# A gated recurrence and the stages around it put into one region, on one Trainium2 core

## The chip, the core and the metric

The kernel runs on one core of one Trainium2 chip. The metric is the device time of one execution in microseconds (us), taken as the median of several runs. Less is better.

## What is computed

The program is a tower of four layers on a hidden state `h` of 64 sequences (`B`) by 32 positions (`T`) by 128 features (`D`); each layer has an attention part and a second part. The change touches the second part of layer 0, a gated recurrence over the 32 positions with a state of 256 values, and the norm and the attention of layer 1 that follow it:

```python
h = h + _L0_ffn_ref(_layernorm(h), ...)
    xz, xr, xc = x @ Wuz.T + buz, x @ Wur.T + bur, x @ Wu.T + bu
    def step(h, inp):
        xz_t, xr_t, xc_t = inp
        z = jax.nn.sigmoid(xz_t + h @ Wwz.T + bwz)
        r = jax.nn.sigmoid(xr_t + h @ Wwr.T + bwr)
        c = jnp.tanh(xc_t + h * r @ Ww.T + bw)
        h_new = z * h + (1.0 - z) * c
        return (h_new, h_new)
    out = jax.nn.sigmoid(jnp.einsum('tbh,dh->btd', hs, Wo) + bo)
h = h + _L1_attn_ref(_layernorm(h), ...)
```

Layer 1's attention makes q, k and v for three window widths, with 8 heads, and sums the three results through one matrix.

## The kernel before

Features lie on the 128 partitions and the 2048 tokens (64 sequences by 32 positions) on the free axis, cut into four chunks of 512 columns (`CH`, `NCH`). The program is a list of stages (`STAGES`). In each stage the four engines run lists of instructions written out by hand; a step is ordered against another engine's by a semaphore that counts that engine's finished steps (`did`, `after`), and nearly every instruction of VectorE and ScalarE also waits for the one before it on its own engine (`last`). Between stages all engines meet (`meet` and `lead`, lines 366 to 379): each drains, reports, and waits until SyncE lets it go.

The part that the change touches has eight stages or rounds of a loop:

- `gru_norm`: mean and variance by matmuls with a constant matrix, the reciprocal root on ScalarE as Ln and Exp (L449, L451), and the product on VectorE (L472) into `xa`. At its end TensorE runs four matmuls whose result nobody reads (`stay_warm`, L545).
- `gru_input`, two rounds: the terms of x for the gates z, r and c of all positions, 24 matmuls in all (L555), read out with their biases by VectorE (L1196) and ScalarE (L1210) into `gx`, in the order of positions.
- `gru_start` clears the first state.
- `gru`: the 32 steps of the recurrence. A gate's sum for both halves of the state (2 by 64 columns) lies in one bank of PSUM. The x term is added by one matmul with the identity (L1230); the state's part is 16 matmuls of 32 output partitions each (L1237), so 48 for the three gates. ScalarE applies Sigmoid (L1258); c is made as 2 * sigmoid(2a) - 1. VectorE makes h * r (L1265), then z * h, 1 - z and their difference (L1269 to L1273), and when c is there the new state (L1276, L1280), which it copies into `hs` (L1282).
- `gru_output`, two rounds: ScalarE and VectorE copy the states into the order of sequences (L1293, L1306), TensorE multiplies by `g_o` (L555), ScalarE applies Sigmoid (L1297), and VectorE adds to `h` (L1310).
- `l1_norm`: the same norm again, with its own four unread matmuls.
- `l1_attention`: TensorE first folds two weight matrices (L1390, L1392), then works through twelve items (four chunks by three widths); q of the first item is the first matmul of L555 there. ScalarE reads q (L821) and writes four masked copies of k (L834).

A step of the trace's matmul rows counts twice what the program says: each float32 matmul shows as two records.

## Time and profile before

| what | value |
| --- | --- |
| median of 3 runs | 1236.28 us |
| lowest, highest | 1233.22, 1237.52 us |
| profiled execution, its time | 1234.78 us |
| profiled execution, its span | 1232.9 us |
| mean granted clock of TensorE | 0.914 of full |
| busy: TensorE, VectorE, ScalarE, GpSimd | 78%, 54%, 40%, 14% of the span |

The span runs from the first to the last instruction; the execution's time has 1.9 us around it. Busy shares are means over stages with different limits, so the rows further down take the touched stretch, 293.9 to 474 us, by itself.

### The profile page before, as it was taken

How to read it: one execution, taken by the hardware profiler on the slowest of the kernel's cores; microseconds unless marked ns; L12 is line 12 of the kernel's file. 1: busy time of each engine (PE TensorE's matmuls, PEld its weight loads, DVE VectorE, ACT ScalarE, POOL GpSimd, SP SyncE). 2: the span in 40 equal slices, each digit the busy share in tenths (PEclk: the TensorE clock that was granted, in tenths of full speed). 3: DMA queues.
4: the chain of work that ended last, by engine and by line, in shares of the span. 5: the costliest groups of instructions: out<-in, count | busy, mean ns of one | idle time of the engine just before them, and what ended most of it. 6: DMA issues, size and time to landing. Idle time of an engine off the chain costs nothing.

```text
span 1232.9 us, 34584 instructions
## 1 busy us (share of the span) xinstructions
PE 956.0 (78%) x15156; PEld 562.0 (46%) x15156; DVE 662.0 (54%) x1142; ACT 495.4 (40%) x756; POOL 177.1 (14%) x133
## 2 busy tenths in 40 slices
PE   0198988947888867897889997655898989669777
PEld 0034444434466633554557995213444444333444
DVE  7233544543555535887572223555577675633763
ACT  0063633413522236776543441335223333325743
POOL 6500000000000000212062216400001110100220
PEclk9998998977999979899789999866899999969899
DMA  8150000000000000000522751100000000000001
GB/s 362 34 215 3 3 3 3 3 3 2 1 5 4 5 1 1 4 3 3 201 71 81 215 166 54 37 1 0 1 2 2 2 2 2 2 1 1 2 2 35
DMA packets 24708, 47.33 MB, mean 38 GB/s; under 512 B 2288, under 2 KB 19056, under 8 KB 22896
## 3 DMA queue, kind: packets, MB, share of 16 engines
q1 hardware_dynamic: 19776, 30.94, 6.9%
q0 software_dynamic: 4784, 14.20, 3.8%
q8 instruction: 120, 1.97, 0.6%
q14 instruction: 28, 0.23, 0.1%
HBM read 37.53 MB, written 7.60 MB: 37 GB/s over the span
## 4 chain that ended last, share of the span: by engine, by line
PE 54%; DVE 20%; ACT 13%; issue 6%; POOL 3%; DMA 1%; ACTq 0%; DVEq 0%; SPq 0%; POOLq 0%
PE psum L555 10%; PE psum L873 6%; PE psum L2231 5%; PE psum L1237 4%; PE psum L1550 3%; PE psum L1559 3%; PE psum L2254 2%; PE psum L490 2%; PE psum L807 2%; PE psum L765 2%; PE psum L962 2%; PE psum L1523 2%; POOL arena L1879 2%; PE psum L712 2%; ACT att L1258 1%
## 5 line engine op out<-in xcount | busy, mean ns | idle before, releaser
L749 POOL TENSOR_TENSOR att<-att,cs 128x1024 f32<-128x1024 f32 x14 | 26.5, 1894 | 695.7 <-DVE att L742 688.7
L555 PE MATMUL psum<-xa,wt 128*128 128x512 f32 (+1 forms) x208 | 102.0, 625 | 9.4 <-SPq L377 4.2
L873 PE MATMUL psum<-xa,wt 128*128 128x512 f32 x192 | 100.3, 638 | 7.7 <-DVE arena L1018 7.0
L1237 PE MATMUL psum<-att,wt 128*32 128x64 f32 x3072 | 56.8, 221 | 19.1 <-DVE att L1265 9.7
L2231 PE MATMUL psum<-arena,wt 128*128 128x512 f32 x128 | 62.3, 632 | 6.4 <-DVE arena L2297 6.4
L555 PEld LDWEIGHTS psum<-xa,wt 128*128 128x128 f32 x208 | 37.9, 196 | 49.3 <-issue 36.2
L1237 PEld LDWEIGHTS psum<-att,wt 128*32 128x32 f32 x3072 | 46.2, 110 | 30.5 <-DVE att L1280 15.0
L1258 ACT ACTIVATE att<-psum 128x128 f32<-128x128 f32 x96 | 26.6, 278 | 75.8 <-PE psum L1237 72.8
L1114 ACT ACTIVATE arena<-psum,cs 128x512 f32<-128x512 f32 x64 | 44.0, 687 | 31.9 <-PE psum L873 27.3
L648 PE MATMUL psum<-cs,arena 128*128 128x128 f32 x16 | 4.4, 433 | 57.6 <-DMA arena<-in_x,arena 57.6
L873 PEld LDWEIGHTS psum<-xa,wt 128*128 128x128 f32 x192 | 32.6, 193 | 33.7 <-issue 20.0
L749 POOL TENSOR_TENSOR arena<-arena,cs 128x1024 f32<-128x1024 f32 x14 | 26.5, 1894 | 144.0 <-DVE arena L742 136.8
L1827 ACT ACTIVATE arena<-psum,arena 128x256 f32<-128x256 f32 x60 | 28.5, 475 | 38.0 <-PE psum L1550 33.0
L555 PE MATMUL psum<-ln,wt 128*128 128x512 f32 x80 | 40.2, 652 | 4.4 <-ACT att L1818 3.7
L2231 PEld LDWEIGHTS psum<-arena,wt 128*128 128x128 f32 x128 | 25.1, 202 | 36.2 <-issue 24.7
L555 PE MATMUL psum<-arena,wt 128*128 128x512 f32 x48 | 26.5, 683 | 14.0 <-ACT arena L2132 12.2
L1018 DVE COPY arena<-psum 128x512 f32<-128x512 f32 x32 | 22.1, 692 | 24.7 <-PE psum L873 22.7
L2254 PE MATMUL psum<-arena,wt 128*128 128x512 f32 x64 | 35.3, 641 | 0.0
L831 ACT ACTIVATE att<-psum,cs 128x512 f32<-128x512 f32 x24 | 16.5, 687 | 43.1 <-PE psum L2231 41.2
L1144 ACT ACTIVATE att<-psum 128x1024 f32<-128x1024 f32 x4 | 4.1, 1024 | 73.3 <-DVE arena L1018 36.9
L807 PEld LDWEIGHTS psum<-att 64*32 64x32 f32 x1792 | 19.0, 111 | 30.7 <-issue 16.2
L765 PE MATMUL psum<-arena 64*32 64x128 f32 x896 | 18.5, 302 | 18.1 <-ACT arena L831 6.9
(379 smaller groups left out, 2113.9 us busy)
## 6 DMA issues: line engine op xcount, KB each, us to landing
arena<-in_x SPq DMA_DIRECT2D x8, 1024.0 KB, 7.4
wt<-in_w SPq DMA_DIRECT2D x3, 2048.0 KB, 11.7
wt<-in_w SPq DMA_DIRECT2D x1, 3592.0 KB, 19.1
slots_in<-arena SPq DMA_DIRECT2D x1, 2432.0 KB, 11.0
slots_out<-arena SPq DMA_DIRECT2D x19, 128.0 KB, 1.9
arena<-slots_in SPq DMA_DIRECT2D x15, 128.0 KB, 4.3
wt<-in_w SPq DMA_DIRECT2D x1, 1792.0 KB, 9.8
out<-arena SPq DMA_DIRECT2D x4, 256.0 KB, 2.3
```

The lines of the kernel that those rows point to most:

```text
L555: ins = pe.matmul(ps[0:m, 0:rhs.shape[-1]] if len(rhs.shape) == 2 else ps[0:m, :].rearrange("p (a b) -> p a b", b=rhs.shape[-1]), lhs, rhs ...
L749: g.tensor_tensor(at.vz.rearrange("p (n x d) -> p n x d", x=2, d=16), at.vt.rearrange("p (n d) -> p n d", d=16).unsqueeze(2).to_broadcast( ...
L765: ins = pe.matmul(two[hh][b4 * T:(b4 + 1) * T, bb * P:(bb + 1) * P], at.q[64 * hh:64 * hh + 64, b * T:(b + 1) * T], at.kx[64 * hh:64 * hh ...
L807: ins = pe.matmul(ps[to:to + 32, b * T:(b + 1) * T], at.vz[rows, b * 64 + 32 * hh:b * 64 + 32 * hh + 32], at.p[hh][rows, b * T:(b + 1) * T ...
L873: pe.matmul(ps, W(name, f * P, (f + 1) * P), part(xa, c), start=True, stop=True).then_inc(*did(f"{name}{c}.{f}"))
L1114: a.activation(by_pair(dst, f)[:, :, x, :], HB(bank("scalar", f"{name}{c}.{f}")), ACT.Copy, scale=C("half", x, x + 1)).then_inc(*did(f"{na ...
L1237: ins = pe.matmul(banks[g, u][j:j + 32, m * B:(m + 1) * B], W(w, k * 256 + m * P + j, k * 256 + m * P + j + 32), src[:, k * B:(k + 1) * B] ...
L1258: a.activation(dst[u % 2], bank("scalar", f"{g}{u}")[:, 0:HW], ACT.Sigmoid, scale=scale).then_inc(*did(f"{g}{u}.sig"))
L1550: ins = pe.matmul(ps[:, f % 2 * SLOTS:(f % 2 + 1) * SLOTS], wide_e[j % 4][:, f * P:(f + 1) * P], slot_x[j % 2], start=True, stop=True)
L1559: ins = pe.matmul(ps[:, k * P:(k + 1) * P], slot_h[j % 2][:, f * SLOTS + k * P:f * SLOTS + (k + 1) * P], wide_e[j % 4][:, 4 * P + f * D:4 ...
L2231: ins = pe.matmul(ps, w(e), part(item_x(i), e), start=b is None and e == 0, stop=e == E2 - 1)
L2254: ins = pe.matmul(ps, part_.wv(e), part(item_x(i), e), start=e == 0, stop=e == E2 - 1)
```

## The change

All eight stages become one stage, `recurrent`, without a meeting inside.

- Norm: as before, but all four means are made ahead of the variances, the four unread matmuls are gone, and the product is written straight into the order of positions (`apply` in `recurrent_vector`). VectorE adds the biases of r and c once.
- x terms: no `gru_input`. In each step TensorE makes the x terms of the next step itself, 8 matmuls of 64 columns for each gate, after c's matmuls. The bias of z comes through four matmuls of 128 columns with a constant (`g_zb`, `halves`); those of r and c are operands of ScalarE's instruction.
- Banks and instructions: each half of r and of c has a bank and an ACTIVATE of 64 columns of its own, and h * r is made in halves; the second halves of the state's matmuls for c wait for the second half of h * r. z stays whole. c uses Tanh.
- State: z * h is no longer reduced by 1 - z, and the state is written directly into `hs`: six VectorE instructions a step (two of them half wide) in place of seven.
- Outputs: every four steps two matmuls of 256 columns (`out`), one Sigmoid two steps later, and an addition to `h` on VectorE after a step's state. No `gru_output`.
- Layer 1's norm follows in the same stage and works in `hs`'s memory. Its first chunk goes on to the attention as soon as it is ready; the last two are finished inside the attention (`norms`), on ScalarE after the second item's copies of k, on VectorE after the first item's values.

The diff, with the lines taken out of the middle left away:

```diff
+    add("g_zb", 128, lambda a: _rows(np.concatenate([a["L0_ffn_buz"].reshape(2, P), a["L0_ffn_bwz"].reshape(2, P)])))
...
+        ("halves", (p[:, None] < 4) & (p[:, None] % 2 == np.arange(2 * B)[None] // B)),
...
-STAGES = ["select", "l0_norm", "l0_attention", "gru_norm", "gru_input", "gru_start", "gru", "gru_output", "l1_norm",
-          "l1_attention", "experts", "state_space",
+STAGES = ["select", "l0_norm", "l0_attention", "recurrent", "experts", "state_space",
           "routed", "tail"]
+        ar.at = 10240
+        GS, NG = 4, T // 4
+        GW, HW = GS * B, 2 * B
+        hs = ar.take(T * HW)
+        gr, gz, gn, gc, gt, gw = [[ar.take(HW), ar.take(HW)] for _ in range(6)]
+        gout = [ar.take(GW) for _ in range(2)]
         gb = keep.take(6)
+        GATES = {"r": ("g_ur", "bur", "bwr"), "z": ("g_uz", "buz", "bwz"), "c": ("g_u", "bu", "bw")}
+        gru_norm = Norm("gn", h, xa, centred, squares)
+        l1_norm = Norm("ln", h, xa, hs[:, 0:TOK], hs[:, TOK:2 * TOK])
+
+        def gate_terms(g, m, u):
+
+            if g == "z":
+                return psum[:, 2, m * B:(m + 1) * B]
+            return psum[:, m if g == "r" else 3 + 2 * (u % 2) + m, 0:B]
+        out_bank = psum[:, 7, 0:GW]
+
+        def state_of(u):
+            return hs[:, u * HW:(u + 1) * HW]
+
+        def half_of(ap, m):
+            return ap[:, m * B:(m + 1) * B]
+
+        def recurrent_tensor(pe):
             pe.wait_ge(rest_loaded, 16 * n_weight_loads)
+
+            def tiles(g, m, k, u, w, src, start, stop):
+
+                for j in range(0, P, 32):
+                    ins = pe.matmul(gate_terms(g, m, u)[j:j + 32, :], W(w, k * 256 + m * P + j, k * 256 + m * P + j + 32),
+                                    src, start=start, stop=stop)
+                if stop:
+                    ins.then_inc(*did(f"{g}{m}.{u}" if g != "z" else f"z.{u}"))
+
+            def x_terms(u):
+                for g in "rzc" if u else "zc":
+                    if g == "z" and u:
+                        pe.wait_ge(*after(f"z.{u - 1}.sig"))
+                    if g == "z":
+                        for j in range(0, P, 32):
+                            pe.matmul(psum[j:j + 32, 2, 0:HW], W("g_zb", j, j + 32), C("halves"), start=True, stop=False)
                     for m in range(2):
+                        tiles(g, m, 0, u, GATES[g][0], xa[:, u * B:(u + 1) * B], g != "z", u == 0 and (g != "z" or m == 1))
+
+            def h_terms(g, m, k, u, w, src):
+                tiles(g, m, k, u, w, half_of(src, k), False, k == 1 and (g != "z" or m == 1))
+
+            def out(n):
+                if n:
+                    pe.wait_ge(*after(f"out{n - 1}.sig"))
+                for m in range(2):
+                    ins = pe.matmul(out_bank.rearrange("p (t b) -> p t b", b=B), W("g_o", m * D, (m + 1) * D),
+                                    hs.rearrange("p (t m b) -> p m t b", m=2, b=B)[:, m, n * GS:(n + 1) * GS, :], start=m == 0, stop=m == 1)
+                ins.then_inc(*did(f"out{n}"))
+
+            for c in range(NCH):
+                gru_norm.mean(pe, c)
+            for c in range(NCH):
+                gru_norm.variance(pe, c)
+            pe.wait_ge(*after("gn.n3"))
+            x_terms(0)
+            for u in range(T):
+                n, s = divmod(u, GS)
+                if u:
+                    past = state_of(u - 1)
+                    pe.wait_ge(*after(f"state{u - 1}"))
+                    for m in range(2):
+                        for k in range(2):
+                            h_terms("r", m, k, u, "g_wr", past)
+                    for m in range(2):
+                        for k in range(2):
+                            h_terms("z", m, k, u, "g_wz", past)
+                    pe.wait_ge(*after(f"hr0.{u}"))
+                    h_terms("c", 0, 0, u, "g_w", gt[u % 2])
+                    pe.wait_ge(*after(f"hr1.{u}"))
+                    h_terms("c", 0, 1, u, "g_w", gt[u % 2])
+                    for k in range(2):
+                        h_terms("c", 1, k, u, "g_w", gt[u % 2])
+                if u + 1 < T:
+                    x_terms(u + 1)
+                if s == 0 and n:
+                    out(n - 1)
+            pe.wait_ge(*after(f"state{T - 1}"))
+            out(NG - 1)
+            ring["next"], ring["reader"] = 0, {}
+            pe.wait_ge(*after(f"add{NG - 1}"))
+            for c in range(NCH):
+                l1_norm.mean(pe, c)
+            for c in range(NCH):
+                l1_norm.variance(pe, c)
+            l1_tensor(pe)
+
+        def recurrent_scalar(a):
+            def gate(g, m, u, dst, func, end):
+                a.wait_ge(*after(f"{g}{m}.{u}"))
+                a.wait_ge(*last())
+                at = 2 * "rzc".index(g) + m
+                a.activation(half_of(dst[u % 2], m), gate_terms(g, m, u), func, bias=gb[:, at:at + 1]).then_inc(*did(end))
+
+            def out(n):
+                a.wait_ge(*after(f"out{n}"))
+                if n >= 2:
+                    a.wait_ge(*after(f"add{n - 2}"))
+                a.wait_ge(*last())
+                a.activation(gout[n % 2], out_bank, ACT.Sigmoid, bias=W("g_bo")).then_inc(*did(f"out{n}.sig"))
+            a.preload_act_table_set("natural_log_exp_and_others")
+            gru_norm.square_scalar(a, 0)
+            gru_norm.square_scalar(a, 2)
+            for c in range(NCH):
+                gru_norm.rstd(a, c)
+            for g in "rc":
+                a.wait_ge(*after(f"bias.{g}"))
+            for u in range(T):
+                n, s = divmod(u, GS)
+                if u:
+                    for m in range(2):
+                        gate("r", m, u, gr, ACT.Sigmoid, f"r{m}.{u}.sig")
+                a.wait_ge(*after(f"z.{u}"))
+                a.wait_ge(*last())
+                a.activation(gz[u % 2], psum[:, 2, 0:HW], ACT.Sigmoid).then_inc(*did(f"z.{u}.sig"))
+                for m in range(2):
+                    gate("c", m, u, gc, ACT.Tanh, f"c{m}.{u}.tanh")
+                if s == 2 and n:
+                    out(n - 1)
+            out(NG - 1)
+            a.preload_act_table_set("natural_log_exp_and_others")
+            l1_norm.square_scalar(a, 0)
+            l1_norm.square_scalar(a, 2)
+            l1_scalar(a)
+
+        def recurrent_vector(v):
+            def add(n):
+                v.wait_ge(*after(f"out{n}.sig"))
+                v.wait_ge(*last())
+                at_t = h[:, :].rearrange("p (b t) -> p t b", t=T)[:, n * GS:(n + 1) * GS, :]
+                v.tensor_tensor(at_t, at_t, gout[n % 2].rearrange("p (t b) -> p t b", b=B), ALU.add).then_inc(*did(f"add{n}"))
+
+            def apply(c):
+                v.wait_ge(*after(f"gn.rstd{c}"))
+                v.wait_ge(*last())
+                v.tensor_tensor(xa[:, :].rearrange("p (t b) -> p b t", b=B)[:, c * CB:(c + 1) * CB, :], HB(part(centred, c)),
+                                HB(part(squares, c)), ALU.mult).then_inc(*did(f"gn.n{c}"))
+            for c in range(NCH):
+                gru_norm.centre(v, c)
+                if c % 2:
+                    gru_norm.square_vector(v, c)
+            for n, g in enumerate("rzc"):
+                if g == "z":
+                    continue
+                _, b1, b2 = GATES[g]
+                v.wait_ge(*last())
+                v.tensor_tensor(gb[:, 2 * n:2 * n + 2], W(b1), W(b2), ALU.add).then_inc(*did(f"bias.{g}"))
+            for c in range(NCH):
+                apply(c)
+            for u in range(T):
+                n, s = divmod(u, GS)
+                p, past = u % 2, state_of(u - 1) if u else None
+                if u:
+                    for m in range(2):
+                        v.wait_ge(*after(f"r{m}.{u}.sig"))
+                        v.wait_ge(*last())
+                        v.tensor_tensor(half_of(gt[p], m), half_of(past, m), half_of(gr[p], m), ALU.mult).then_inc(*did(f"hr{m}.{u}"))
+
+                v.wait_ge(*after(f"z.{u}.sig"))
+                if u:
                     v.wait_ge(*last())
+                    v.tensor_tensor(gw[p], past, gz[p], ALU.mult).then_inc(*did(f"zh{u}"))
+                v.wait_ge(*last())
+                v.tensor_scalar(gn[p], gz[p], -1.0, 1.0, ALU.mult, ALU.add).then_inc(*did(f"omz{u}"))
+                v.wait_ge(*after(f"c0.{u}.tanh"))
+                v.wait_ge(*after(f"c1.{u}.tanh"))
+                v.wait_ge(*last())
+                if u == 0:
+                    v.tensor_tensor(state_of(u), gc[p], gn[p], ALU.mult).then_inc(*did(f"state{u}"))
+                    continue
+                v.tensor_tensor(gc[p], gc[p], gn[p], ALU.mult).then_inc(*did(f"zc{u}"))
+                v.wait_ge(*last())
+                v.tensor_tensor(state_of(u), gc[p], gw[p], ALU.add).then_inc(*did(f"state{u}"))
+                if s == 3 and n:
+                    add(n - 1)
+            add(NG - 1)
+            for c in range(NCH):
+                l1_norm.centre(v, c)
+                if c % 2:
+                    l1_norm.square_vector(v, c)
+            l1_norm.apply(v, 0)
+            l1_vector(v)
 
 
         ar = new_arena()
...
-        def series_vector(v, n_items, scale, mask, finish, lag):
+        def series_vector(v, n_items, scale, mask, finish, lag, first=None):
...
+            if first is not None:
+                first()
...
-        def series_scalar(a, n_items, scale, qk, heads):
+        def series_scalar(a, n_items, scale, qk, heads, first=None):
...
+            if first is not None:
+                first()
...
-                mm(pe, f"s{n}.q", f"s{n}.q_read", [], [(W(f"l1_qkv{s}", 0, D), part(xa, c))])
+                mm(pe, f"s{n}.q", f"s{n}.q_read", [f"ln.n{c}"], [(W(f"l1_qkv{s}", 0, D), part(xa, c))])
...
-            series_vector(v, L1N, 0.25, mask, finish, 2)
+
+            def norms():
+                l1_norm.apply(v, 2)
+                l1_norm.apply(v, 3)
+            l1_norm.apply(v, 1)
+            series_vector(v, L1N, 0.25, mask, finish, 2, norms)
...
-            series_scalar(a, L1N, lambda n: 1.0 if bands[n % 3] else 0.25, qk, heads)
+
+            def norms():
+                l1_norm.rstd(a, 2)
+                l1_norm.rstd(a, 3)
+            l1_norm.rstd(a, 0)
+            l1_norm.rstd(a, 1)
+            series_scalar(a, L1N, lambda n: 1.0 if bands[n % 3] else 0.25, qk, heads, norms)
...
```

**Order on TensorE, one step.** Before, from the wait for the state to the x terms of the next step (L1237 the state's parts, L1230 the identity):

```order
L1237 MATMUL psum<-att,wt 32x64 [waits gru_vector_done]
L1237 MATMUL psum<-att,wt 32x64 x15
L1230 MATMUL psum<-arena,cs 128x128 [waits gru_scalar_done] x3
L1237 MATMUL psum<-att,wt 32x64 [waits gru_vector_done]
L1237 MATMUL psum<-att,wt 32x64 x31
```

After, the same with an output behind it (L1206 the matmuls of a gate with the state, `arena`, or with x, `xa`; L1217 the bias of z; L1228 the output):

```order
L1206 MATMUL psum<-arena,wt 32x64 [waits recurrent_vector_done]
L1206 MATMUL psum<-arena,wt 32x64 x11
L1206 MATMUL psum<-xa,wt 32x64 x8
L1217 MATMUL psum<-cs,wt 32x128 [waits recurrent_scalar_done]
L1217 MATMUL psum<-cs,wt 32x128 x3
L1206 MATMUL psum<-xa,wt 32x64 x16
L1228 MATMUL psum<-arena,wt 128x256 x2
L1206 MATMUL psum<-arena,wt 32x64 [waits recurrent_vector_done]
L1206 MATMUL psum<-arena,wt 32x64 x31
```

What follows c's 16 matmuls was 3 matmuls of 128 columns; it is now 24 of 64 columns and 4 of 128, and in every fourth step 2 of 256 columns. c's matmuls have a second wait after the first four.

**Order on ScalarE, where the recurrence starts.** Before:

```order
L2970 UNCONDITIONAL_BRANCH
L1258 ACT_TABLE_LOAD [waits gru_scalar_done]
L1258 ACTIVATE att<-psum 128x128 [waits gru_tensor_done]
L1258 ACTIVATE att<-psum 128x128 [waits gru_scalar_done,gru_tensor_done] x5
L1258 ACTIVATE att<-psum 128x128 [waits gru_scalar_done,gru_tensor_done,gru_vector_done]
L1258 ACTIVATE att<-psum 128x128 [waits gru_scalar_done,gru_tensor_done] x2
```

After (L517, L519 the norm, L1296 the sigmoid of z, L1274 the halves of c and then of r):

```order
L517 ACTIVATE att<-psum,cs 128x512 [waits recurrent_scalar_done,recurrent_tensor_done]
L519 ACTIVATE att<-att,cs 128x512 [waits recurrent_scalar_done]
L1296 ACT_TABLE_LOAD [waits recurrent_tensor_done,recurrent_scalar_done,recurrent_vector_done]
L1296 ACTIVATE arena<-psum 128x128 [waits recurrent_vector_done]
L1274 ACTIVATE arena<-psum,small 128x64 [waits recurrent_scalar_done,recurrent_tensor_done] x4
L1296 ACTIVATE arena<-psum 128x128 [waits recurrent_scalar_done,recurrent_tensor_done]
```

Before, the load of the function table waits only for ScalarE's own count; now it stands behind a wait for TensorE's too. There is no other table load until the recurrence is over. A step has five instructions where it had three.

**Order on VectorE, one step.** Before:

```order
L1265 TENSOR_TENSOR att<-att 128x128 [waits gru_vector_done,gru_scalar_done]
L1269 TENSOR_TENSOR att<-att 128x128 [waits gru_vector_done,gru_scalar_done]
L1271 TENSOR_SCALAR att<-att 128x128 [waits gru_vector_done]
L1273 TENSOR_TENSOR att<-att 128x128 [waits gru_vector_done]
L1276 SCALAR_TENSOR_TENSOR att<-att 128x128 [waits gru_vector_done,gru_scalar_done]
L1280 TENSOR_TENSOR att<-att 128x128 [waits gru_vector_done,gru_tensor_done]
L1282 COPY arena<-att 128x128 [waits gru_vector_done]
```

After (L1338 the halves of h * r, L1343 z * h, L1345 1 - z, L1352 and L1354 the state):

```order
L1338 TENSOR_TENSOR arena<-arena 128x64 [waits recurrent_vector_done,recurrent_scalar_done] x2
L1343 TENSOR_TENSOR arena<-arena 128x128 [waits recurrent_vector_done,recurrent_scalar_done]
L1345 TENSOR_SCALAR arena<-arena 128x128 [waits recurrent_vector_done]
L1352 TENSOR_TENSOR arena<-arena 128x128 [waits recurrent_vector_done,recurrent_scalar_done]
L1354 TENSOR_TENSOR arena<-arena 128x128 [waits recurrent_vector_done]
```

Only one product stands in place of the subtraction and the copy that were there.

## Rows read from the trace of the kernel before

**Rows 1.** Granted clock and busy time, three stretches: us, PE, PEld, DVE, ACT, POOL busy, PEclk.
```profile
307.00:333.10 26.10, 21.09 (x48) 8.91 (x48) 14.02 (x19) 13.51 (x12) 0.00 (x0) 1.00 0.00 0
333.10:437.80 104.70, 84.47 (x3264) 70.01 (x3264) 61.07 (x224) 27.93 (x97) 0.00 (x0) 1.00 0.02 4
437.80:458.80 21.00, 11.38 (x16) 4.36 (x16) 5.37 (x9) 7.03 (x8) 0.00 (x0) 0.75 0.00 0
```

**Rows 2.** Timeline of one recurrent step: start us, us, engine, line, operation.
```profile
346.42 0.29 DVE L1280 TENSOR_TENSOR att<-att 128x128 f32<-128x128 f32 x1
...
346.77 1.10 PE L1237 MATMUL psum<-att,wt 128*32 128x64 f32 x64 [0.26 <-DVE att L1280]
347.54 0.67 ACT L1258 ACTIVATE att<-psum 128x128 f32<-128x128 f32 x2 [1.55 <-PE psum L1237]
347.85 0.29 DVE L1265 TENSOR_TENSOR att<-att 128x128 f32<-128x128 f32 x1 [0.87 <-ACT att L1258]
...
348.19 0.65 PE L1237 MATMUL psum<-att,wt 128*32 128x64 f32 x32 [0.33 <-DVE att L1265]
...
348.78 0.94 PE L1230 MATMUL psum<-arena,cs 128*128 128x128 f32 x6
348.91 0.28 ACT L1258 ACTIVATE att<-psum 128x128 f32<-128x128 f32 x1 [0.70 <-PE psum L1237]
349.23 0.29 DVE L1276 SCALAR_TENSOR_TENSOR att<-att 128x128 f32<-128x128 f32 x1
349.62 0.29 DVE L1280 TENSOR_TENSOR att<-att 128x128 f32<-128x128 f32 x1
```

**Rows 3.** Groups by line and form: busy us, mean ns of one, idle before it.
```profile
L1258 ACT ACTIVATE att<-psum 128x128 f32<-128x128 f32 x96 | 26.6, 278 | 75.8 <-PE psum L1237 72.8
L1297 ACT ACTIVATE att<-psum,vec 128x512 f32<-128x512 f32 x4 | 2.8, 688 | 9.3 <-PE psum L555 9.3
L1954 ACT ACTIVATE small<-psum,vec 128x64 f32<-128x64 f32 x1 | 0.3, 315 | 0.0
L1637 DVE TENSOR_TENSOR arena<-cs,arena 128x32 f32<-128x32 f32 x2 | 0.4, 192 | 0.1
L1196 DVE TENSOR_SCALAR arena<-psum,small 128x512 f32 x12 | 13.0, 1083 | 8.0 <-PE psum L555 8.0
```

**Rows 4.** Timeline of ScalarE in layer 1's attention, four instructions and the next.
```profile
476.02 3.46 ACT L834 ACTIVATE att<-psum,small,cs 128x512 f32<-128x512 f32 x4 [0.17 <-PE psum L555]
479.57 0.69 ACT L821 ACTIVATE arena<-psum,vec 128x512 f32<-128x512 f32 x1
```

**Rows 5.** Timeline of the norm ahead of the recurrence.
```profile
294.45 2.84 PE L422 MATMUL psum<-h,cs 128*128 128x512 f32 x6 [1.21 <-SPq L377]
...
299.76 0.69 DVE L468 TENSOR_TENSOR att<-att 128x512 f32<-128x512 f32 x1
...
305.50 0.69 DVE L472 TENSOR_TENSOR xa<-att 128x512 f32<-128x512 f32 x1 [0.84 <-ACT att L451]
```

**Rows 6.** Timeline of ScalarE as the recurrence starts.
```profile
333.26 1.28 ACT L1258 ACT_TABLE_LOAD   x1 [1.62 <-SPq L379]
```

**Rows 7.** Granted clock from the end of the recurrence on.
```profile
437.00:440.80 3.80, 0.00 (x0) 0.00 (x0) 1.41 (x4) 1.76 (x3) 0.00 (x0) 1.00 0.01 2
441.60:445.00 3.40, 3.40 (x5) 1.35 (x4) 0.60 (x2) 0.69 (x1) 0.00 (x0) 0.50 0.00 0
445.00:448.40 3.40, 1.22 (x3) 0.19 (x1) 1.14 (x2) 0.69 (x1) 0.00 (x0) 1.00 0.00 0
```

**Rows 8.** Timeline: second step, last state, start of layer 1's attention.
```profile
337.12 0.26 PE L1237 MATMUL psum<-att,wt 128*32 128x64 f32 x4 [0.24 <-DVE att L1280]
...
437.46 0.29 DVE L1280 TENSOR_TENSOR att<-att 128x128 f32<-128x128 f32 x1
...
472.66 0.93 PE L1390 MATMUL psum<-wt 128*128 128x128 f32 x6 [1.61 <-SPq L377]
...
474.02 4.54 PE L555 MATMUL psum<-xa,wt 128*128 128x512 f32 x10
```

226 lines of the change are left out of this document (13 added, 213 removed).

## The prediction

> **What bounds it now.** I read the views in this order. First the stretches: from 307.0 to 333.1 us TensorE makes the x terms, 21.09 us busy of 26.1; the recurrence follows to 437.8; the outputs take 21.0 us with TensorE busy 11.38 and a granted clock of 0.75 [rows 1]; norm and weight folding take the rest to 474. Apart from the recurrence these are serial passes with the engines' meetings between them. Then one step of the recurrence: a ring of waits through three engines, 3.20 us from one state to the next [rows 2]. TensorE starts r at 346.77; ScalarE has r's sigmoid from 347.54, VectorE h * r from 347.85; c's matmuls start at 348.19, its sigmoid at 348.91, the two state products at 349.23 and 349.62. Nobody is full; what counts is the length of that ring. Third, the prices by form and the gap between neighbours on ScalarE [rows 3, 4]; last, the edges [rows 5 to 8]. I compare within the profiled execution: 1234.78 us, of which the span is 1232.9; the median of the runs is 1236.28, so the sum may sit about 1.5 too low for a median.
>
> **Head of the region.** Up to the norm's last product nothing changes but the order of four means; that product starts at 305.50 [rows 5]. It now writes every element of a sequence 64 columns further on. The nearest write with a jump in it, 128 by 512 columns, took 1083 ns against 0.69 us for a plain product [rows 3, 5]; I take 1.08, so xa is ready at 306.6. The x terms of step 0: four bias matmuls side by side cost what one full matmul of 128 columns does, 0.25 us (three take 0.74 and a tail, 0.94 in all), and 16 records of z at 14.1 ns each ((1.10 - 0.65) / 32) are 0.23, with 0.27 from there to ScalarE (0.72 from c's start to its sigmoid, less 32 records) [rows 2]: 307.4. Here comes a new wait. The table load of 1.28 us ran beside TensorE's first matmuls, from 333.26 [rows 6]; in the order of the change it stands behind TensorE's count, so it starts when z is there: 308.7. Behind it queue z's sigmoid and both halves of c: 0.28, then twice 0.09 + 0.315, to 309.8; the state and its way to TensorE, 0.04 + 0.29 + 0.055, to 310.2. The second step starts its recurrent matmuls there instead of at 337.12 [rows 8]: **-26.9**. The four unread matmuls are gone too, so TensorE is idle from the last variance, some 0.9 us after the last square's end at 300.45 [rows 5], to 306.6. After the recurrence TensorE was idle for over 3.8 us, and from 441.6 it was granted only half, 1.2 instead of 2.4 GHz [rows 7]. I expect that here too, for as long as in that row or twice as long: in such a step 64 matmul records of r and z take 1.8 us, c's 0.9, the x terms 1.9, a sum of 4.6 against a ring of 3.4. One to two steps of that, **+2** (bounds 0 and 5).
>
> **A step of the recurrence.** Removed: a subtraction and a copy on VectorE. Neither was on the ring; the copy ran beside TensorE's matmuls, so nothing for both. The state loses the extra wait that made a gap of 0.10 (349.23 + 0.29 to 349.62); now 0.035. Halving changes both passages through ScalarE. An ACTIVATE of 128 columns without a bias took 278 ns; one of 64 columns with a bias from memory took 315 [rows 3]. The smaller one is dearer, and there are two. They queue: after an ACTIVATE the next, waiting for another engine as well, starts 0.09 us later (476.02 + 3.46 to 479.57) [rows 4]. Counted from r's first matmul: the first half of r is ready at 0.77 less 16 records, 0.545. Then 0.315, 0.09, 0.315: 1.265. The second half of h * r: 0.03, and a 64-column product of 0.225 (between 192 ns at 32 columns and 0.29 at 128) [rows 2, 3]: 1.52. To TensorE 0.05: 1.57, where before it was 1.42. The first half of c has 8 records left: 0.72 less 24 records is 0.38, so 1.95; its second half is ready at 2.18 but queues: 0.315, 0.09, 0.315 to 2.67. Then 0.04 + 0.29, 0.035 + 0.29, 0.055: **3.38 us** against 3.20. Whatever the halves gain on TensorE, ScalarE takes back. Bounds: 3.03, if the halves did not queue, and 3.45, if a further wait costs 0.06. z's sigmoid is ready after r's and before c's; z * h and 1 - z end at about 2.3, before they are needed.
>
> TensorE's new work lies in the idle time before the state. c's matmuls end at 1.91, the x terms (48 records, 0.68, and the bias, 0.25) at 2.84, so 0.5 us of cover is left; without it each 0.1 more would be 0.1 per step. The output of every fourth step, two matmuls of 256 columns, doesn't fit: 48 records of 512 columns took 21.09 us [rows 1], so four of 256 are 0.88, which ends at 3.72 and makes the next r 0.34 late, seven times: 2.4 us. The outputs' Sigmoid (about 0.47 us by 315 at 64 and 688 ns at 512 columns [rows 3]) starts at 2.76 and ends before the next r at 3.38 + 0.545. The addition to h (0.42, or 0.66 with the jumps) starts at 3.4 and must end by 4.2, when h * r comes: it fits. Finally the stretched steps: 31 steps from 337.12 to 437.75 are 3.246 each, 0.04 over the plain one, 1.3 us in all, and TensorE, which then reads 152 records a step instead of 102, may stumble in proportion: 1.9.
>
> Sum for 31 steps: 104.8 + 2.4 + 1.9 = 109.1 against 100.6 [rows 8]: **+8.5** (bounds -1 and +12).
>
> **Tail.** From the last state (437.75) to q of layer 1 (474.02) it was 36.3 us. Now the last output: 0.05 + 0.88 + 0.27 + 0.47 + 0.04 + 0.6 + 0.05 = 2.4. The norm: its last square ended 6.0 us after its first mean (294.45 to 299.76 + 0.69) [rows 5], 0.3 sooner with the means first; then the last variance, 0.05 + 0.88, the weight folding, 1.36 (472.66 to 474.02) [rows 8], and q: 8.0. Together 10.4, **-25.9**. The first chunk's product comes three pairs of Ln and Exp (about 1.5 us each) ahead of the last, which started 11.05 us after the first mean, so it is there before the folding ends. Two such pairs, 2.9 us, stand ahead of the first Exp of the attention; VectorE needs that Exp only after the second item's scores, so I charge 0.5 (bounds 0 and 1.9). Half clock after the idle gaps of 1.4 and 1.2 us around the last output: 0.8 (bounds 0 and 2). So **-24.6**.
>
> Sum: 1234.8 - 26.9 + 2 + 8.5 - 24.6 = **1193.8**, say 1194. The gain is in the passes that vanish; the recurrence itself gets longer.
>
> **Where the Trainium skill differs.** The rows show 0.09 us between neighbours on ScalarE [rows 4]. The Trainium skill (ScalarE: Activation LUTs, What ACT_TABLE_LOAD costs) says that back-to-back ACTIVATEs overlap by about 93 ns. By that the second half would start 0.22 after the first instead of 0.405, and the sum would be some 10 us less; since the code waits for ScalarE's own count each time, I go by the rows.
>
> **Rivals.**
> - The halves do not queue (a second ACTIVATE starts as soon as its matmuls are there, at 0.77 and at 2.00). For it: ScalarE is only 27.93 us busy in 104.7 [rows 1]. Against: the row of 0.09 and the wait for its own count. The ring is then 3.03, 10.9 less, and the outputs are 0.17 later seven times, 1.2 more: **1184**. Chance 0.14.
> - TensorE becomes the bound in part of the steps: half clock in five or more steps, or instructions that come late; one late start of 0.3 per step is 9 us, five half-clock steps at 1.2 are 6. For it: half as many records again, and steps that stretched already. Against: the granted clock was 1.00 through the recurrence [rows 1]. **1203**, up to 1212. Chance 0.16.
> - Slower than before: the half clock stays. Then TensorE is the whole step: 96 records of the state and 56 of the x terms, (1.35 + 0.93) times two is 4.6, and an output is 1.8 more with nothing to cover it: 31 x 4.6 + 7 x 1.8 = 155 against 109: 1194 + 46 = **1240**. It decides from some 28 of the 31 steps. Against: at 1.2 GHz the engine would be without a gap, and after 3.4 us of such work it was granted 2.4 GHz again [rows 7]. Chance 0.02.
> - It doesn't do what it says: Sigmoid and Tanh alternate, and a table load for each (twice 1.28 in 31 steps) would add 79: 1273. The built order has no load between them. Chance 0.01.
>
> **The numbers.** Forecast 1194 with chance 0.67 (its own range 1186 to 1202). Predicted time 1194; range 1182 to 1207, which takes in the fast rival and the nearer part of the third engine's. A measurement of this kernel tells about 0.3% from no change; 0.3% is 3.7 us, far inside the gain. Faster 0.96, same 0.01, slower 0.03.
>
> **What would show it.** Right: the second step's recurrent matmuls (L1206 on arena) start near 310 to 312 where they started at 337; 3.3 to 3.45 us from state to state, with the second half of each gate on ScalarE 0.4 us behind the first and TensorE idle ahead of the state; a longer step after each output; the table load after the first z matmuls; q of layer 1 about 10.4 us after the last state. Wrong: a step below 3.1 or above 3.6, a clock below 0.9 over the recurrence, or a first attention item that lags by more than 2 us.

## The result, and the profile after

| | before | after |
|---|---|---|
| median of four runs, us | 1236.45 | 1220.74 |
| lowest to highest, us | 1233.22 to 1237.52 | 1218.26 to 1227.73 |
| profiled execution: time, span, us | 1234.78, 1232.9 | 1218.26, 1216.2 |

The ratio is 0.989 [0.984, 0.993]: faster by 15.7 us or 1.1%, where the forecast was 42 us. 1220.74 lies 26.7 above the forecast and outside its range.

The stretches after, to be held against [rows 1]: us, busy time of PE, PEld, DVE, ACT, POOL, granted clock, DMA share, GB/s.

```profile
293.90:307.00 13.10, 7.17 (x17) 2.96 (x16) 9.04 (x13) 8.18 (x11) 0.00 (x0) 0.95 0.00 1
307.00:311.30 4.30, 3.05 (x92) 2.74 (x96) 0.73 (x3) 2.19 (x4) 0.00 (x0) 0.50 0.00 0
311.30:442.50 131.20, 98.75 (x4701) 81.24 (x4693) 52.33 (x193) 50.94 (x162) 0.00 (x0) 0.98 0.02 5
442.50:457.00 14.50, 13.26 (x41) 6.88 (x42) 8.22 (x15) 8.19 (x12) 0.00 (x0) 1.00 0.00 0
```

The passes that vanish did vanish. But the 31 steps take 131.0 us where the forecast had 109.1, and where before they took 100.6. From state to state it is 3.59 to 5.57 us, in the mean 4.24. No engine is full: TensorE is busy 98.75 of 131.2. The lines of that stretch say what it stands idle for (busy us, mean ns; idle us before, by what ended it):

```profile
L1206 PE MATMUL psum<-arena,wt 128*32 128x64 f32 x2976 | 63.1, 225 | 19.8 <-issue 10.5 <-DVE arena L1354 6.2 <-DVE arena L1338 0.7
...
L1206 PE MATMUL psum<-xa,wt 128*32 128x64 f32 x1456 | 36.6, 224 | 9.3 <-issue 9.3
...
L1217 PE MATMUL psum<-cs,wt 128*32 128x128 f32 x240 | 13.8, 278 | 1.9 <-issue 1.9
```

The ring, here and below, is the chain of waits from one state to the next through the three engines. Idle time that ends with "issue" is time in which the engine waited for nothing that the profile shows: 10.5 + 9.3 + 1.9 = 21.7 us. Before, all 3072 matmuls of this kind (L1237) had 0.2 us of it. In the timeline it is one hole of some 0.8 us at a time (start us, us, what):

```profile
335.22 0.29 DVE L1354 TENSOR_TENSOR arena<-arena 128x128 f32<-128x128 f32 x1
...
335.56 0.41 PE L1206 MATMUL psum<-arena,wt 128*32 128x64 f32 x11 [0.57 <-DVE arena L1354]
...
336.74 1.94 PE L1206 MATMUL psum<-arena,wt 128*32 128x64 f32 x85 [0.77 <-issue]
337.10 0.72 ACT L1274 ACTIVATE arena<-psum,small 128x64 f32<-128x64 f32 x2 [1.73 <-PE psum L1206]
...
338.49 0.41 PE L1206 MATMUL psum<-xa,wt 128*32 128x64 f32 x16
...
338.72 0.40 PE L1217 MATMUL psum<-cs,wt 128*32 128x128 f32 x8
...
338.93 0.50 PE L1206 MATMUL psum<-xa,wt 128*32 128x64 f32 x19
339.33 0.29 DVE L1352 TENSOR_TENSOR arena<-arena 128x128 f32<-128x128 f32 x1 [0.56 <-ACT arena L1274]
...
340.19 0.36 PE L1206 MATMUL psum<-xa,wt 128*32 128x64 f32 x11 [0.76 <-issue]
...
340.35 0.26 PE L1206 MATMUL psum<-arena,wt 128*32 128x64 f32 x2
...
340.39 0.23 PE L1206 MATMUL psum<-xa,wt 128*32 128x64 f32 x2
340.40 2.06 PE L1206 MATMUL psum<-arena,wt 128*32 128x64 f32 x94
...
343.65 0.31 PE L1217 MATMUL psum<-cs,wt 128*32 128x128 f32 x3 [0.76 <-issue]
```

Count from hole to hole. From 336.74 to the next hole: 85 + 16 + 8 + 19 = 128 matmul records, each with its weight load, 256 instructions. From 340.19 on: 11 + 2 + 2 + 94, then 16 of the x terms and three of L1217 before the hole, 128 again. It stays so through all 31 steps: 26 times the weight loads stand still for more than 0.5 us with "issue" behind, and the number of loads from one such hole to the next is always 128, 256 or 384. The restarts here are 3.45 and 3.46 us apart (336.74, 340.19, 343.65). The queues of the instruction fetch, before and then after, point the same way (packets, MB):

```profile
q8 instruction: 120, 1.97, 0.6%
```

```profile
q8 instruction: 131, 2.15, 0.7%
```

2.15 MB in 131 packets is 16.4 KB each, which makes 64 bytes for each of 256 instructions; I call one such packet a page. In the recurrence the packets now start every 3.47 us (median of 36 intervals, the shortest 3.35), before every 3.90 (median of 24). Each of the 26 holes ends 1.21 to 1.55 us after a packet has ended, and the next packet starts 1.03 us or more after that restart; a packet itself takes 0.96 us. In the lines above a packet lies from 337.81 to 338.72, TensorE goes on at 340.19, and the next one starts at 341.28. These three parts make up the 3.45 us; why they follow each other like this no run shows. So TensorE got its instructions in pages, no faster than one per 3.45 us or so, and the change raised what a step needs from 102 records, 0.80 pages, to 152, 1.19 pages. 31 x 152 records and 28 of the outputs are 37.0 pages; at 3.45 that is 128 us, against the 131 measured and the ring's 109. The Trainium skill (Runtime: NRT & Kernel Launch, Instruction fetch mechanics) has the blocks of 16 KiB and 256 instructions, fetched by the sequencer's own queue, and there the trace agrees; it also says that the fetch is hidden by the rate of issue. This trace does not agree: 21.7 us of it stand open.

The two edges. Start us, us, what, of the head:

```profile
306.21 1.02 DVE L1317 TENSOR_TENSOR xa<-att 128x512 f32<-128x512 f32 x1 [0.50 <-ACT att L519]
...
307.29 0.65 PE L1217 MATMUL psum<-cs,wt 128*32 128x128 f32 x8 [5.01 <-DVE xa L1317]
...
308.56 1.28 ACT L1296 ACT_TABLE_LOAD   x1 [2.38 <-PE psum L1206]
309.86 0.28 ACT L1296 ACTIVATE arena<-psum 128x128 f32<-128x128 f32 x1
...
311.47 2.79 PE L1206 MATMUL psum<-arena,wt 128*32 128x64 f32 x96
```

and of the tail:

```profile
442.49 1.13 PE L1228 MATMUL psum<-arena,wt 128*128 128x256 f32 x4 [1.46 <-DVE arena L1354]
...
443.66 0.47 ACT L1281 ACTIVATE arena<-psum,vec 128x256 f32<-128x256 f32 x1 [1.93 <-PE psum L1228]
...
444.17 0.64 DVE L1312 TENSOR_TENSOR h<-h,arena 128x256 f32<-128x256 f32 x1 [0.98 <-ACT arena L1281]
...
453.09 4.54 PE L555 MATMUL psum<-xa,wt 128*128 128x512 f32 x10
...
463.00 0.69 ACT L517 ACTIVATE arena<-psum,cs 128x512 f32<-128x512 f32 x1
...
464.54 0.69 ACT L517 ACTIVATE arena<-psum,cs 128x512 f32<-128x512 f32 x1
...
465.33 1.96 PE L765 MATMUL psum<-att 64*32 64x128 f32 x64 [7.69 <-ACT arena L517]
```

The head has the table load behind the first z, as forecast. The tail reaches q of layer 1 as forecast too. Then comes something that was not in the sum: the attention's first scores start 12.2 us after q, where before they started 5.6 us after it (474.02 to 479.62). The last row names the cause: TensorE waits for a Ln of the norm. The banks of PSUM go round in a ring of eight, and the scores want one in which a variance still stands; ScalarE reads that variance only after the second item's copies of k. TensorE idles 7.69 us and comes back at half clock (the same matmuls take 1.96 us instead of 1.15).

### The profile page after: what moved, and what is told of

It reads as the page before. It is cut to its first block, busy times and chain, and to the rows that moved or that the text cites. A ratio compares the mean times of both kernels' runs of the same rounds, so it can differ in the third digit from the quotient of the medians.

```text
span 1216.2 us, 37272 instructions
## 1 busy us (share of the span) xinstructions
PE 931.2 (77%) x16596; PEld 558.5 (46%) x16596; DVE 638.9 (53%) x1089; ACT 500.6 (41%) x806; POOL 176.9 (15%) x133
## 3 DMA queue, kind: packets, MB, share of 16 engines
q8 instruction: 131, 2.15, 0.7%
## 4 chain that ended last, share of the span: by engine, by line
PE 55%; DVE 20%; ACT 13%; issue 7%; POOL 3%; DMA 1%; ACTq 0%; DVEq 0%; SPq 0%; POOLq 0%
PE psum L555 8%; PE psum L873 6%; PE psum L2299 5%; PE psum L1206 4%; PE psum L1618 3%; PE psum L1627 3%; PE psum L490 3%; PE psum L2322 2%; PE psum L807 2%; PE psum L765 2%; PE psum L962 2%; PE psum L1591 2%; POOL arena L1947 2%; ACT arena L1274 2%; PE psum L712 2%
## 5 line engine op out<-in xcount | busy, mean ns | idle before, releaser
L873 PE MATMUL psum<-xa,wt 128*128 128x512 f32 x192 | 100.1, 637 | 8.7 <-DVE arena L1018 7.0
L555 PE MATMUL psum<-xa,wt 128*128 128x512 f32 x160 | 81.5, 637 | 5.2 <-ACT arena L2768 2.6
L1206 PE MATMUL psum<-arena,wt 128*32 128x64 f32 x2976 | 63.1, 225 | 19.8 <-issue 10.5
L1274 ACT ACTIVATE arena<-psum,small 128x64 f32<-128x64 f32 x126 | 39.6, 315 | 70.6 <-PE psum L1206 64.3
L1206 PEld LDWEIGHTS psum<-arena,wt 128*32 128x32 f32 x2976 | 49.0, 112 | 34.0 <-issue 16.6
L873 PEld LDWEIGHTS psum<-xa,wt 128*128 128x128 f32 x192 | 32.7, 193 | 34.7 <-issue 20.5
L1206 PE MATMUL psum<-xa,wt 128*32 128x64 f32 x1520 | 38.5, 228 | 9.3 <-issue 9.3
L555 PEld LDWEIGHTS psum<-xa,wt 128*128 128x128 f32 x160 | 29.7, 203 | 33.9 <-issue 20.0
L2299 PEld LDWEIGHTS psum<-arena,wt 128*128 128x128 f32 x128 | 25.2, 202 | 34.4 <-issue 24.5
L1338 DVE TENSOR_TENSOR arena<-arena 128x64 f32<-128x64 f32 x62 | 14.0, 225 | 46.8 <-ACT arena L1274 46.6
L555 PE MATMUL psum<-arena,wt 128*128 128x512 f32 x48 | 26.6, 685 | 14.5 <-ACT arena L2200 12.2
L1206 PEld LDWEIGHTS psum<-xa,wt 128*32 128x32 f32 x1520 | 31.9, 116 | 11.0 <-issue 10.9
L490 PE MATMUL psum<-h,cs 128*128 128x512 f32 x56 | 31.6, 690 | 6.3 <-SPq L377 3.7
```

The source lines that it names most:

```text
L490: pe.matmul(ps, C("mean"), part(self.src, c), start=True, stop=True).then_inc(*did(f"{k}.mean{c}"))
L555: ins = pe.matmul(ps[0:m, 0:rhs.shape[-1]] if len(rhs.shape) == 2 else ps[0:m, :].rearrange("p (a b) -> p a b", b=rhs.shape[-1]), lhs, rhs ...
L873: pe.matmul(ps, W(name, f * P, (f + 1) * P), part(xa, c), start=True, stop=True).then_inc(*did(f"{name}{c}.{f}"))
L1206: ins = pe.matmul(gate_terms(g, m, u)[j:j + 32, :], W(w, k * 256 + m * P + j, k * 256 + m * P + j + 32), src, start=start, stop=stop)
L1274: a.activation(half_of(dst[u % 2], m), gate_terms(g, m, u), func, bias=gb[:, at:at + 1]).then_inc(*did(end))
L2299: ins = pe.matmul(ps, w(e), part(item_x(i), e), start=b is None and e == 0, stop=e == E2 - 1)
```

## The experiments

Theory A: the supply of TensorE's instructions, one page of 128 matmul records per 3.45 us, sets the step. Rivals: the new waits between ScalarE's and VectorE's halves; TensorE's own time. Ratios are against the kernel before, which ran again beside each group of experiments at 1236.92 to 1237.37 us. Steps are read from the profiled execution, from the start of one state's write to the next.

**More instructions in the kernel before.** `before_small` is the kernel before, with 24 tiny matmuls a step that nobody reads, 8 ahead of each of the three matmuls with the identity (150 records, 1.17 pages):

```diff
+                    for j in range(8):
+                        q = 32 * (j % 4)
+                        pe.matmul(banks[g, u][q:q + 32, HW:HW + 4], C("ident", q, q + 32), h[:, 0:4], start=True, stop=True)
```

> The kernel before, with 24 matmuls of 32 output partitions and 4 columns more in each step of the recurrence, ahead of the matmuls with the identity, into unused columns of the same banks; nobody reads them. Theory (instructions): 102 + 48 records a step make 1.18 pages of 16384 bytes, at 3.45 us each 4.05 us a step instead of 3.25: 25 us more, 1261. Rival (only TensorE's own time counts): 48 records of about 15 ns are 0.7 us, of which 0.45 us is covered: 0.25 a step, 8 us more at most, 1244.

Measured: 1270.67 us, ratio 1.027 [1.024, 1.031], 34 us slower, where the theory had 25 and the rival 8. A step takes 4.28 us in the mean instead of 3.25, with a page each 3.50 us (median), and the holes that end with "issue" are again multiples of 128 weight loads apart. But they are not all of it. The end of one step:

```profile
348.30 0.29 DVE L1283 TENSOR_TENSOR att<-att 128x128 f32<-128x128 f32 x1
348.48 0.29 PE L1232 MATMUL psum<-h,cs 128*32 128x4 f32 x12 [0.28 <-issue]
...
348.70 0.49 PE L1233 MATMUL psum<-arena,cs 128*128 128x128 f32 x2
349.12 0.31 PE L1232 MATMUL psum<-h,cs 128*32 128x4 f32 x16
...
349.36 0.49 PE L1233 MATMUL psum<-arena,cs 128*128 128x128 f32 x2
...
349.78 1.10 PE L1240 MATMUL psum<-att,wt 128*32 128x64 f32 x64
```

The state is written at 348.59, and TensorE starts the next r only at 349.78: it still has x terms to make, 0.66 us for each gate from start to start (348.70 to 349.36). The shortest steps are 3.77 us where before they were 3.20. So about half of the added 1.03 us a step is TensorE's own time, which the rival had put at 0.25, and about half are the holes. With no halves in this kernel, the run shows that records bring holes without them; what the holes cost it does not show cleanly, and the weight of the proof lies on the next two runs.

**Fewer instructions in the kernel after.** `x_full` makes the x terms and z's bias with full 128-column matmuls, 7 instead of 28 a step (110 records instead of 152, 0.86 pages). The waits of ScalarE and VectorE stay as they are:

```diff
-                        for j in range(0, P, 32):
-                            pe.matmul(psum[j:j + 32, 2, 0:HW], W("g_zb", j, j + 32), C("halves"), start=True, stop=False)
+                        pe.matmul(psum[:, 2, 0:HW], W("g_zb"), C("halves"), start=True, stop=False)
...
-                        tiles(g, m, 0, u, GATES[g][0], xa[:, u * B:(u + 1) * B], g != "z", u == 0 and (g != "z" or m == 1))
+                        ins = pe.matmul(gate_terms(g, m, u), W(GATES[g][0], m * P, (m + 1) * P), xa[:, u * B:(u + 1) * B],
+                                        start=g != "z", stop=stop)
```

> The changed kernel, but the x terms and the bias of z are made by matmuls over all 128 output partitions: 7 instead of 28 a step, the same sums. Theory (TensorE is short of instructions): the changed kernel's trace shows a 16384-byte instruction fetch about every 3.45 us in the recurrence, and TensorE standing still for about 1.0 us with no releaser once per 128 matmul records; 152 records a step then take 4.1 us. With 110 records the supply allows 2.97 us, so the ring of waits decides again: full-width matmuls of 64 columns take about 0.12 us a record, c's matmuls end at 1.91, 12 records 1.45 and the bias 0.25, so 3.6 us a step, 31 steps and the outputs about 118 us instead of 131, the kernel near 1208. Rival (TensorE's own work, the clock or the ring is longer than I took): nothing gets shorter, since the full-width matmuls take longer; 131 us or more, 1221 or more.

Measured: 1214.55 us, ratio 0.981 [0.978, 0.985], 6.2 us below the kernel after and 6.5 above the 1208 that the theory had. The steps become regular: 3.71, and 4.63 at an output. The holes of 0.8 us are gone, though TensorE now works longer: it is busy 117.63 of 122.9 us instead of 98.75 of 131.2. With fewer records and more work the stretch got shorter, which TensorE's own time and the halves' waits, both still there, can't explain. Now TensorE's time is the next bound. `x_late` also moves c's x terms into TensorE's wait for h * r:

```diff
+                    x_terms(u, "c")
                     pe.wait_ge(*after(f"hr0.{u}"))
```

> As x_full, and c's x terms are made between z's matmuls and the wait for h * r, where TensorE is idle. Theory (instructions): the step falls to the ring of ScalarE and VectorE, 3.38 us by my sum; 31 x 3.38 and seven outputs that come 0.65 us too late are 109 us, the kernel near 1199. If the two halves of a gate do not queue, 3.05 us and 1189. Rival (TensorE's work): 131 us or more, 1221 or more.

Measured: 1209.21 us, ratio 0.978 [0.975, 0.982]; steps 3.60, and 4.38 at an output. Better again, but 10 above its forecast of 1199, and a plain step is 0.2 above the ring. Its TensorE rows of one step:

```profile
361.55 1.10 PE L1206 MATMUL psum<-arena,wt 128*32 128x64 f32 x64
362.58 0.66 PE L1219 MATMUL psum<-xa,wt 128*128 128x64 f32 x4
363.17 0.65 PE L1206 MATMUL psum<-arena,wt 128*32 128x64 f32 x32
363.75 0.66 PE L1219 MATMUL psum<-xa,wt 128*128 128x64 f32 x4
364.25 0.44 PE L1216 MATMUL psum<-cs,wt 128*128 128x128 f32 x2
364.52 0.56 PE L1219 MATMUL psum<-xa,wt 128*128 128x64 f32 x4
```

There is hardly a gap: four full records take 0.50 to 0.59 us from one start to the next (363.75 to 364.25, 362.58 to 363.17), where 16 tiled ones, 32 columns wide and four side by side, do the same work in 0.22 (`final`, below). The forecast had 0.12 us a record, but took it that c's x terms fit into the wait for h * r. They don't quite: c's own matmuls start 1.62 us after r's, and in the ring of the prediction even the second half of h * r is there at 1.57, with a quarter of them done before. So there are two prices, one in pages and one in the engine's time, and they pull apart.

**Whole gates.** `whole` is `x_late` with r and c as z is: bias by a matmul (`g_rb`, `g_cb`), one ACTIVATE of 128 columns, one product h * r.

```diff
-                for m in range(2):
-                    gate("c", m, u, gc, ACT.Tanh, f"c{m}.{u}.tanh")
+                gate("c", u, gc, ACT.Tanh, f"c.{u}.tanh")
...
+                    pe.matmul(psum[:, {"r": 0, "z": 2, "c": 3 + u % 2}[g], 0:HW], W(f"g_{g}b"), C("halves"), start=True, stop=False)
```

> x_late with r and c as whole 128-column gates: their biases come from a matmul as z's does, one ACTIVATE per gate, one h * r product, and c's matmuls wait once. Theory of the ring: r ready at .72, ACTIVATE .28 to 1.00, product to 1.33, c from 1.37 to 2.09, ACTIVATE to 2.37, two products to 3.05, TensorE at 3.1; a step of 3.1 instead of 3.60, the output's steps 3.9, 31 steps 16 us less: 1193. The halves then cost .5 a step, because ScalarE's two queue (.72 for a pair against .28). Rival 1 (supply of instructions: 115 matmul records a step are .9 pages, at 3.45 us a page 3.1 us, with a stall whose place wanders): mean 3.4 to 3.5, 1197 to 1200. Rival 2 (the halves' overlap with TensorE gives back what the pairs cost): 3.5 to 3.6, 1207 to 1210.

Measured: 1220.49 us, 11 us slower than `x_late`, ratio 0.987 [0.984, 0.990]; steps 3.91, 4.83 at an output. All three cases missed. The row of the stretch says why:

```profile
319.80:443.80 124.00, 122.96 (x3443) 111.15 (x3442) 46.13 (x157) 28.31 (x97) 0.00 (x0) 1.00 0.02 4
```

TensorE is busy 122.96 of 124.0 us. The two biases, about 0.3 us each from one start to the next (z's in `x_late`: 364.25 to 364.52), went onto an engine that had been busy 117.42 of 120 us in `x_late`. What ScalarE's halves cost could not be seen in this way.

**Outputs cut in two.** `outs_split` puts each of an output's two matmuls into the wait for h * r of a step of its own:

```diff
+                    if s < 2 and n:
+                        out(n - 1, (s,))
                     pe.wait_ge(*after(f"hr0.{u}"))
```

> x_late with each group's output cut in two: its first matmul goes into TensorE's wait for h * r of the first step of the next group, its second into that of the second step, instead of both behind the x terms. Theory (the output has no cover behind the x terms and costs .78 us in seven steps, 4.38 against 3.60): the seven steps fall to about 3.65 and the time by 5 us, to 1204. Rival (the long step is not the two matmuls but ScalarE's and VectorE's part of the output, or an instruction page that comes late whatever the order): the steps keep .5 or more and the time stays within 2 us of 1209.

Measured: 1209.35 us against `x_late`'s 1209.21: nothing. The number is the rival's, but not for either of its reasons. Two steps of 4.09 stand where one of 4.38 stood (0.49 twice for 0.78 once). In `x_late` that wait is already full of c's x terms (362.58 to 363.17 above), so whatever is put there delays c.

**The table load.** `table_first` asks for the sigmoid table ahead of the wait for z:

```diff
+            a.preload_act_table_set("sigmoid_and_others")
```

> x_late with ScalarE's load of the sigmoid table written ahead of its wait for the first z, behind the norm's last Exp. Theory: the load (1.3 us) then runs beside VectorE's product and TensorE's x terms, the first z sigmoid starts about 1.3 us sooner and the time falls by 1.3 us, to 1208 (below what a measurement tells apart; the trace of the head decides). Rival (the load sits behind the count wherever it is written, or the step after starts later for the clock): nothing moves.

Measured: 1208.47 us, 0.7 less than `x_late`, which the runs can't tell apart. In the trace the load does run beside VectorE's last product (303.64 to 304.92, product from 303.65), but from that product to the second step's matmuls it is still 5.54 us (309.19) against 5.88. The first x terms run at half clock, and these matmuls (2.66 us for twelve) are the next thing to be late.

**Layer 1's norm.** `norms_first` is the kernel after with all four Ln and Exp ahead of the attention:

```diff
-            series_scalar(a, L1N, lambda n: 1.0 if bands[n % 3] else 0.25, qk, heads, norms)
+            series_scalar(a, L1N, lambda n: 1.0 if bands[n % 3] else 0.25, qk, heads)
```

> The changed kernel, but ScalarE finishes the last two chunks of layer 1's norm right after the first two, ahead of the attention's first q and k. Theory (a bank): the first score matmuls wait for the bank of the fourth variance, which ScalarE reads only after two items' copies of k (start 12.2 us after q where it was 5.6 before); now they start about 4.8 us sooner, and the kernel is 4 to 5 us faster, near 1216. Rival (the late start is made up for later in the attention, or is ScalarE's own load): no change, 1219 to 1222.

Measured: 1220.05 us, 0.7 less than after: not to be told apart, and in the rival's range. The trace shows the mechanism, though: first scores 6.9 us after q instead of 12.2,

```profile
463.28 1.15 PE L765 MATMUL psum<-att 64*32 64x128 f32 x64 [2.37 <-ACT att L834]
```

and from q to the end of the attention 121.5 us instead of 126.2. The profiled execution gave it back elsewhere: 1.4 us in the recurrence (mean step 4.28 against 4.24), and 2.9 us between the last state and q, 13.6 instead of 10.7, where 6.8 us at half clock fell into the norm (from 444.3). So 4.6 us is the size in this pair of traces. In the seven traces of this stage with the late Ln the stretch from q to the end takes 126.2 to 127.8 us, in the five with all Ln first 121.5 to 125.7. Its size in the total stays open.

**Sum of the parts on whole gates.** `combo` has `whole`, outputs in the waits, the table and the norms.

> Whole gates, outputs in the waits for h * r, the sigmoid table ahead of the first z, and all of layer 1's Ln and Exp ahead of its attention, on top of x_late. If the parts add up: 1209 - 16 - 5 - 1.3 - 3 = 1184. If one page of instructions per 3.45 us is the next bound (115 records and an output's four in every fourth step are .91 pages, 3.15 us a step), the steps come to 3.2 to 3.3 and the time to 1186 to 1189.

Measured: 1215.12 us, ratio 0.982 [0.980, 0.985], 31 us above the sum. Steps of 3.91 and, twice per output, 4.40. The first term of the sum, minus 16 for whole gates, was plus 11 in fact.

**Each matmul in the form that its place wants.** `c_tiled` goes back from `x_late` to tiles for c's x terms alone. They are the only ones on the ring.

```diff
+                        if g == "c":
+                            tiles(g, m, 0, u, GATES[g][0], xa[:, u * B:(u + 1) * B], True, stop)
+                            continue
```

> x_late with c's x terms again as four tiles of 32 columns side by side (16 matmul records instead of 4), still in TensorE's wait for h * r; r's and z's stay full. The earlier rows give two prices: a full 128-column matmul of 64 columns costs TensorE .14 us a record, a record of 32 columns 14 ns, so a gate's x terms cost .56 full and .23 tiled; but each gate tiled adds 12 records of the 128 that a page of instructions holds. Theory (both prices count): c starts when the second half of h * r is there and its first part before, the step falls from 3.60 to 3.41 to 3.45, the output's from 4.38 to 4.2 to 4.3, the time by 5 to 6 us, to 1203; 122 records a step are .95 pages, 3.3 us at 3.45 a page, still below. Rival (supply alone counts, more records are worse): 3.6 or more, 1209 or above.

Measured: 1206.22 us, ratio 0.976 [0.973, 0.978], 3.0 below `x_late`, where 5 to 6 were expected (the profiled execution, 1201.37, is the fastest of the four). A plain step takes 3.40 us, fourteen times of thirty exactly so: the ring of the prediction, 3.38. At an output 4.18, where its 3.38 + 0.34 had 3.72. Four steps in ten are longer than that pattern, by up to 0.5, and holes that end with "issue" come back at 122 records, 0.95 pages (mean step 3.67).

`best` moves z's bias into the wait for h * r too (with a second bank for z) and puts half an output behind the x terms of two steps each, with the table and the norms; `best_warm` adds five unread matmuls while TensorE waits for the normed input:

```diff
                     x_terms(u, "c")
+                    if u + 1 < T:
+                        z_bias(u + 1)
...
+                if s < 2 and n:
+                    out(n - 1, (s,))
...
+            for _ in range(5):
+                pe.matmul(psum[:, 1, :], C("mean"), h[:, 0:CH], start=True, stop=True)
             pe.wait_ge(*after("gn.n3"))
```

> c_tiled with z's bias in the wait for h * r as well (z gets a second bank, c gives one up), each output's two matmuls behind the x terms of two different steps, the sigmoid table ahead of the first z, and all Ln and Exp of layer 1 ahead of its attention. TensorE per step after c: r's and z's x terms, .5 each, to 3.02 of 3.41; half an output to 3.5. Mean step 3.46 instead of 3.85 (-12), table -1.3, Ln and Exp -3: 1193 if all add up. If pages of instructions bound it (122.9 records, .96 pages), steps of 3.3 to 3.5 with a stall now and then, and 1195 to 1199.

> best with five unread matmuls of 512 columns (the mean matrix times h, into a bank that nobody reads) between the norm's last variance and TensorE's wait for the normed input, so that TensorE is busy from 301 to 306. Theory (the half clock of the first 10 us costs one to two us, since TensorE bounds those steps): the granted clock stays 1.00 over the first steps, they take 3.4 to 3.6 instead of up to 5.4, and the time is 1 to 3 us below best. Rival (the steps wait for the ring, or the extra matmuls delay the x terms): within 1 us of best or above it.

Measured: `best` 1202.43 us (1195.78 to 1205.64), ratio 0.971 [0.968, 0.974], above both of its forecasts; `best_warm` 1199.03, ratio 0.970 [0.968, 0.972]. The bias (0.49 as a row) on the ring made a plain step 3.65, and the last step, which has no bias to make, takes 3.40; outputs in halves cost 0.13 each. In the total the warming can't be told from nothing, since `best` spreads over 10 us. In the head it shows: from VectorE's last product to the second step's matmuls 3.66 us (304.56 to 308.22) instead of 5.46 (308.12 to 313.58), at a granted clock of 1.00 instead of 0.50.

`final` takes the bias back behind c and each output back into one block, and keeps the three edges.

> c_tiled with z's bias left behind c's matmuls, where TensorE has the room, and the three edges of best_warm: the sigmoid table ahead of the first z, all Ln and Exp of layer 1 ahead of its attention, and five unread matmuls of 512 columns (mean matrix times h, into a bank that nobody reads) while VectorE finishes the normed input. In best_warm the bias ahead of c's second half delayed c and a plain step took 3.65 instead of c_tiled's 3.40, an output's two 3.78 each: a mean of 3.71. Theory (TensorE's place, not its load alone, decides): steps of 3.40, 4.18 at an output, some 3.6 in the mean with the few late pages that c_tiled showed (its mean was 3.67), 31 steps 1.5 to 3.5 us less than best_warm's 1199.0: 1196 to 1198. Rival (the late pages of c_tiled come as often or more, since an output now is one block again): mean 3.7 or above, 1199 or above.

Measured: **1193.80 us** (1190.92 to 1196.74), ratio 0.966 [0.963, 0.968], the fastest of all. That it equals the prediction's sum, 1193.8, is chance: this is another kernel, and its steps are 3.65 in the mean. Some of them:

```profile
342.77 1.10 PE L1206 MATMUL psum<-arena,wt 128*32 128x64 f32 x64
343.69 0.41 PE L1206 MATMUL psum<-xa,wt 128*32 128x64 f32 x16
343.91 0.93 PE L1206 MATMUL psum<-arena,wt 128*32 128x64 f32 x32
344.78 0.66 PE L1222 MATMUL psum<-xa,wt 128*128 128x64 f32 x4
345.27 0.44 PE L1216 MATMUL psum<-cs,wt 128*128 128x128 f32 x2
345.55 0.56 PE L1222 MATMUL psum<-xa,wt 128*128 128x64 f32 x4
346.17 1.10 PE L1206 MATMUL psum<-arena,wt 128*32 128x64 f32 x64
...
349.57 0.42 PE L1206 MATMUL psum<-arena,wt 128*32 128x64 f32 x15
350.19 0.91 PE L1206 MATMUL psum<-arena,wt 128*32 128x64 f32 x49 [0.19 <-issue]
```

3.40 from r to r (342.77, 346.17, 349.57), and then, at 350.19, a page that came late. The mean is 3.65.

## Why the prediction was wrong

The step that failed is the term for the stretched steps: the supply of TensorE's instructions was put at 1.9 us for the 31 steps, scaled from before, and it is a bound that cost 20. Two of the signs that the prediction had set for being wrong came true: a step above 3.6 (4.24), and a first attention item that lags by more than 2 us. Term by term, in the profiled execution (1218.26 against the sum's 1193.8, 24.5 more):

- **Head, -26.9: right to about 1 us.** The second step's matmuls start at 311.47; 310.2 was forecast. 0.7 of it was there before the norm began (first mean at 295.15 instead of 294.45); the clock fell to half at 305.6, while TensorE was idle, so the x terms ran at half already. The exposed table load is where it was put, though taking it away saves only 0.3 as long as the clock is half.
- **The ring, 3.38: right.** The halves queue on ScalarE (pairs of 0.72 us), a half product takes 0.225, and where instructions and TensorE's time allow it, the step is 3.40. The rival that the halves don't queue falls.
- **The stretched steps, 1.9: here it failed.** The prediction saw that TensorE reads 152 records a step instead of 102 and that before "steps stretched already", and scaled a small excess in proportion. The supply isn't in proportion, it is a bound: at 0.80 pages a step it hides under the ring, at 0.95 the first holes show, at 1.19 it sets the step. The 31 steps took 131.0 where the text had 109.1 and 2 for the clock: 19.9 us of the 24.5, near the 21.7 us of idle time that ends with "issue". The rival "instructions that come late" was the mechanism, but its 0.3 a step, 9 us, was the wrong size and its chance, 0.16, too low. The price could be read in the trace of before. There the 24 intervals between pages in the recurrence go from 3.34 to 5.42 us, and eight of them lie between 3.34 and 3.50; no interval of the whole execution is shorter than 3.34 (nor, in all 14 traces, shorter than 3.26). 1.19 pages at 3.34 to 3.50 make a step of 4.0 to 4.2 us, 123 to 129 us for 31 of them; the sum's upper end had 3.45 for the ring and +12 in all.
- **Outputs, 0.34 each: too small.** Where the step is otherwise 3.40, an output adds 0.78. The 0.5 us of cover that the sum had for the x terms is not there once they are full matmuls; in the kernel after itself the holes cover the term, and it can't be read apart.
- **Half clock at the start, +2:** it was there for 10 us, from 305.6 to 315.9, of which TensorE worked from 307.29 on. The first step, state to state, took 4.0 us (311.04 to 315.05), no longer than the steps at full clock, so its own cost can't be read apart here. Where no page was late it can: in `x_late` a step that was at half clock up to 320.4 took 5.39 us (317.48 to 322.87) against 3.60, and the heads of `best` and `best_warm` differ by 1.8.
- **Tail to q, 10.4: right.** 10.65.
- **The attention's start, +0.5 (bounds 0 and 1.9) and 0.8 for the clock: wrong.** From q to the end of the attention it took 126.2 us instead of 118.6, 7.5 more, 6.2 over the sum. The half clock came not around the last output (the granted clock is 1.00 from 442.5 to 457.0) but at 462.6, in TensorE's wait for that bank. The prediction asked when VectorE needs the first Exp, and not who waits for the bank that a late Ln still has to read.
- The stages behind, untouched, took 3.3 us less in this execution: 637.0 against 640.3 us. The experiments on the kernel after have 634.4 to 639.6 for them. The longer ones tend to have more time at half clock there (134.7 us before, 127.8 after, 122.6 in `c_tiled`, 146.9 in `best`); why the clock differs between executions no run explains.

1.3 + 19.9 + 0.3 + 6.2 - 3.3 = 24.4.

## What to carry to other kernels

Count a stage's instructions as well as its busy time: in a loop with many small matmuls, the records per step over 128 (each is a matmul with its weight load), times the shortest time between pages seen in the trace, is a floor under the step. It stays nearly invisible until it comes close to the ring: at 0.95 pages, 3.3 us against a ring of 3.40, the first holes showed. A matmul has two prices, instructions and engine time; use small tiles only where their time is on the ring, and full ones where there is room. When a reader of a ring of banks is moved back in its engine's order, ask who is next in line for that bank.

## What the runs showed of the hardware

- TensorE's instructions come in packets of 16.4 KB, 256 instructions. In the kernel after, where they bound the recurrence, the packets started every 3.47 us (median of 36 intervals), with holes of some 0.8 us on TensorE between; in 14 traces, 1724 intervals, none is shorter than 3.26 us.
- One gate's x terms as 16 records of 32 columns, four side by side, took 0.22 us from start to next start (343.69 to 343.91 in `final`), as four records of 128 columns 0.49 (344.78 to 345.27). A weight load of 128 columns took 191 ns in the mean, one of 32 columns 110 ns (`final`).
- Ahead of the x terms TensorE was idle for 5.0 us; within that time the granted clock fell to half (1.2 GHz), and it stayed there for 10.2 us, 8.6 of them work (kernel after). With five unread matmuls in that gap it stayed at 1.00 (`best_warm`, `final`).
